# A DLRM tower on one core: one store for each chunk's gathered rows, and a re-ordered head

## The edit

The partitions of a chunk's gathered rows are laid out field by field (partition = field * 4 + group; before group * 32 + field), by another order of `ids`, `field_base` and `picks`. The four stores of 32 partitions, half of them issued by ScalarE in chunks 0 and 1, become one store of 128 partitions from SyncE. The spread over the zeroed tile, eight copies of 32 partitions and a memset, becomes two ANDs of 128 partitions with a new mask input. In the head ScalarE copies the weights also into PSUM, and VectorE takes their low parts from there, after both spreads and, for layer 2, after chunk 0's layer 0. The orders of pairs and gathers in chunks 0 to 2 are new.

```diff
-FIRST_MADE = {1: [2, 3, 6, 7, 0, 1, 4, 5], 2: [3, 1, 0, 4, 2]}
-FIRST_USE = {1: [2, 6, 3, 7, 1, 0, 4, 5], 2: [3, 0, 1, 4, 2]}
+FIRST_MADE = {1: [3, 2, 7, 6, 0, 1, 4, 5], 2: [1, 3, 0, 4, 2]}
+FIRST_USE = {1: [2, 3, 6, 7, 1, 0, 4, 5], 2: [3, 1, 0, 4, 2]}
+SECOND_MADE = [0, 2, 1, 3, 4, 5, 6, 7]
...
+        w_banks = {1: (0, 3), 2: (5, 8)}
+        w_psum = {n: banks[:, a:b, :].rearrange("p s n -> p (s n)")[:, 0:n_split[n]]
+                  .rearrange("p (t m) -> p t m", m=MAPS) for n, (a, b) in w_banks.items()}
...
-        def all_copies(j):
-
-            return bass.AP(tensor=scratch, offset=j * PER_GROUP * EMBED,
-                           ap=[[ROWS * COLS, CHUNKS], [COLS, FIELDS], [FIELDS * COLS, COPIES],
-                               [1, PER_GROUP * EMBED]])
-
-        def store_group(eng, c, s, j):
+
+        every_copy = bass.AP(tensor=scratch, offset=0,
+                             ap=[[ROWS * COLS, CHUNKS], [PER_GROUP * EMBED, 128], [FIELDS * COLS, COPIES],
+                                 [1, PER_GROUP * EMBED]])
+
+        def store_rows(c, s, eng):
 
             eng.dma_start(
-                all_copies(j)[c],
-                gathered[s][j * FIELDS:(j + 1) * FIELDS, :].unsqueeze(1)
-                .to_broadcast([FIELDS, COPIES, PER_GROUP * EMBED]),
+                every_copy[c],
+                gathered[s][:, :].unsqueeze(1).to_broadcast([128, COPIES, PER_GROUP * EMBED]),
             ).then_inc(scratch_written[s], 16)
...
-                for j in range(GROUPS // 2):
-                    store_group(sp, 0, 0, j)
-                sp.wait_ge(scratch_written[0], 16 * GROUPS)
+                store_rows(0, 0, sp)
+                sp.wait_ge(scratch_written[0], 16)
...
                 if starts_at_zero(c):
+                    gather_two(0, 1)
                     for g in [g for g in FIRST_MADE[1] if KIND[1][g] == "P"]:
                         take_low(1, c, s, g)
-                    pool.wait_ge(rows_ready, 3)
-                    pool.wait_ge(first_spread, 2)
-                    free_buffer(0, 0)
-                    stage_rows(2, 0)
-                    rows_there()
-                    gather_two(0, 2)
+                    gather_two(1, 2)
                     take_square_low(1)
-                    gather_two(2, 2)
+                    gather_two(3, 3)
                     take_low(2, c, s, 1)
-                    gather_two(4, 1)
+                    gather_two(6, 1)
                     take_low(2, c, s, 4)
-                    gather_two(5, 3)
+                    gather_two(7, 1)
                     free_buffer(1, 0)
                     stage_rows(3, 1)
                     return
 
-                begun = 0 if isinstance(c, int) and c == 1 else LEAD
+                begun = 0 if isinstance(c, int) and c <= 2 else LEAD
+                begins = 0 if isinstance(c, int) and c <= 1 else LEAD
                 take_low(1, c, s, 0)
-                if not begun:
+                if isinstance(c, int) and c == 1:
                     rows_there()
                 take_low(1, c, s, 3)
-                gather_two(begun, 2 - begun)
+                fed = 2 if begins else 1
+                gather_two(begun, fed - begun)
                 take_low(1, c, s, 4)
                 take_low(1, c, s, 7)
-                gather_two(2, 3)
+                gather_two(fed, 3)
...
-            for n in (1, 2):
-                nc.scalar.copy(wh[n][:, :, :], wraw[n]).then_inc(high_weights, 1)
-            for h in range(2):
-                act.wait_ge(first_gathered[h], 16 * PER_GROUP // 2)
-            for j in range(GROUPS // 2, GROUPS):
-                store_group(act, 0, 0, j)
+            nc.scalar.copy(wh[1][:, :, :], wraw[1]).then_inc(high_weights, 1)
+            nc.scalar.copy(w_psum[1], wraw[1]).then_inc(weights_in_psum, 1)
+            nc.scalar.copy(wh[2][:, :, :], wraw[2]).then_inc(high_weights, 1)
...
-                    act.wait_ge(gather_done[1], 16 * PER_GROUP)
-                    for j in range(GROUPS // 2, GROUPS):
-                        store_group(act, 1, 1, j)
-                    for g in (0, 1, 4, 5):
+                    for g in (0, 1, 4):
                         take_high(1, c, s, g)
                     copy_x(1, 1, 0)
+                    take_high(1, c, s, 5)
...
+
+            act.wait_ge(made["W"], 1)
+            nc.scalar.copy(w_psum[2], wraw[2]).then_inc(weights_in_psum, 1)
             pass_on0(0)
...
-                nc.vector.tensor_tensor(wl[n][:, :, :], wraw[n], wh[n][:, :, :],
+                dve.wait_ge(weights_in_psum, n)
+                nc.vector.tensor_tensor(wl[n][:, :, :], w_psum[n], wh[n][:, :, :],
                                         ALU.subtract).then_inc(low_weights, 1)
...
                 if first:
+                    make(2, c, s, 1)
                     make(2, c, s, 3)
-                    make(2, c, s, 1)
                     make(2, c, s, 0)
                     make(2, c, s, 4)
                     take_low(2, c, s, 0)
                     make(2, c, s, 2)
+                    dve.wait_ge(h1_ready, 2)
+                    layer1(1, 1, 0, SECOND_MADE[:1])
                     take_low(2, c, s, 2)
                     return
...
-                for j in range(GROUPS):
-                    rows, n = slice(j * FIELDS, (j + 1) * FIELDS), PER_GROUP * EMBED // 2
-                    copied = nc.vector.tensor_copy(
-                        spread[rows, (2 * j + h) * n:(2 * j + h + 1) * n], gathered[0][rows, h * n:(h + 1) * n])
-                copied.then_inc(first_spread, 1)
+                n = PER_GROUP * EMBED // 2
+                nc.vector.tensor_tensor(
+                    spread[:, :].bitcast(i32).rearrange("p (j h n) -> p j h n", h=2, n=n)[:, :, h, :],
+                    gathered[0][:, h * n:(h + 1) * n].bitcast(i32).unsqueeze(1).to_broadcast([128, GROUPS, n]),
+                    own_group[:, :].unsqueeze(2).to_broadcast([128, GROUPS, n]),
+                    ALU.bitwise_and).then_inc(first_spread, 1)
...
-            dve.wait_ge(cleared, 1)
+            dve.wait_ge(groups_loaded, 16)
             spread_out(0)
+            spread_out(1)
             take_weights_low(1)
-            spread_out(1)
-            take_weights_low(2)
             dve.wait_ge(xall_loaded[0], 16)
             layer0_first(0)
             layer0_first(1)
             dve.wait_ge(sq_high, 1)
             nc.vector.tensor_tensor(zsq[:, :], sqpart[:, :], sqhigh[:, :], ALU.subtract).then_inc(sq_low, 1)
+            take_weights_low(2)
```

More of the change, by code:

```diff
@@ L157, in wait, with dlrm_tower @@
         eng.wait_ge(semaphore, count)
-def dlrm_tower(nc, tables, ids, field_base, dense_t, w0a, w0b, w0sq, masks, picks,
+def dlrm_tower(nc, tables, ids, field_base, dense_t, w0a, w0b, w0sq, masks, picks, groups,
                w1_whole, w1_split, w2_whole, w2_split,
@@ L182, in dlrm_tower @@
         base_sb = sb("base_sb", [128, 1])
+        own_group = sb("own_group", [128, GROUPS], i32)
         rows_sb = sb("rows_sb", [128, CHUNKS * PER_GROUP], i32)
@@ L246, in dlrm_tower @@
                     [plow[m // PAIR][:, m % PAIR, :] for m in range(BLOCKS1)]]
+        banks = ctx.enter_context(nc.psum_tensor("banks", [128, 8, COLS], fp32))
         flat = pfull[:, :, :, :].rearrange("p s t n -> p (s t n)")
@@ L254, in dlrm_tower @@
         y_sb = whole[3][0:1, :, :].rearrange("p t n -> p (t n)")
-        banks = ctx.enter_context(nc.psum_tensor("banks", [128, 8, COLS], fp32))
         y0, y1, y2 = (banks[:, n, :] for n in range(3))
@@ L284, in dlrm_tower @@
         picks_loaded = sem("picks_loaded")
+        groups_loaded = sem("groups_loaded")
         first_gathered = [sem(f"first_gathered{h}") for h in range(2)]
-        cleared = sem("cleared")
         first_spread = sem("first_spread")
@@ L297, in dlrm_tower @@
         high_weights = sem("high_weights")
+        weights_in_psum = sem("weights_in_psum")
         low_weights = sem("low_weights")
@@ L377, in _ @@
             sp.dma_start(ids_sb[:, :], ids).then_inc(ids_loaded, 16)
+            sp.dma_start(own_group[:, :], groups).then_inc(groups_loaded, 16)
             sp.dma_start(pick, picks).then_inc(picks_loaded, 16)
@@ L403, in feed @@
                 block_free(0)
-                for j in range(GROUPS // 2 if first else GROUPS):
-                    store_group(sp, c, s, j)
-                sp.wait_ge(scratch_written[s], 16 * GROUPS * (turn + 1))
+                store_rows(c, s, sp)
+                sp.wait_ge(scratch_written[s], 16 * (turn + 1))
                 sp.dma_start(xall[s][:, :], every_field[c]).then_inc(xall_loaded[s], 16)
@@ L469, in free_buffer @@
             def free_buffer(s, turn):
-                pool.wait_ge(scratch_written[s], 16 * GROUPS * (turn + 1))
+                pool.wait_ge(scratch_written[s], 16 * (turn + 1))
             def chunk(c, s, turn, next_turn):
@@ L500, in chunk @@
                     return
-                begun = 0 if isinstance(c, int) and c == 1 else LEAD
```

(62 more changed lines are left out.)

## The program it belongs to

```python
# 1024 samples, 32 fields, 16 numbers a field
e = stack([tbl_f[ids[:, f]] for f in range(32)], axis=1)        # 1024 x 32 x 16
x0 = h = e
for i in range(3):                                              # three cross layers, 128 maps each
    z = (x0[:, :, None, :] * h[:, None, :, :]).reshape(B, F * G, E)
    y = relu(einsum('oc,bce->boe', W[i], z) + b[i])
    # layers 0 and 1: the first 64 maps are kept, the other 64 are the next h; layer 2 keeps all
xs = sum(concatenate(kept, axis=1), axis=2)                     # 1024 x 256
h = concatenate([xs, dense_ctx], axis=1)
h = maximum(h @ W_top1 + b_top1, 0); h = maximum(h @ W_top2 + b_top2, 0)
y = h @ W_top3
```

## The kernel as it stood

| | |
|---|---|
| time, median of 3 runs | 950.15 us (949.99 to 950.34) |
| profiled execution: time | 950.43 us |
| profiled execution: span | 948.6 us |
| TensorE busy | 931.6 us (98%) |
| VectorE busy | 897.3 us (95%) |
| ScalarE busy | 588.2 us (62%) |
| GpSimd busy | 749.0 us (79%) |
| granted TensorE clock | full speed in all 40 slices of the span |

### One profiled run, no edit

One profiled execution on the slowest core, in us unless ns is written; L12 is line 12 of the kernel. 1 busy time (PEld: TensorE's weight loads), 2 busy tenths in 40 slices (PEclk: granted clock), 3 DMA queues, 4 the chain that ended last, 5 costly groups with the idle time before them and its releaser, 6 DMA issues.

```text
span 948.6 us, 12043 instructions
## 1 busy us (share of the span) xinstructions
PE 931.6 (98%) x3188; PEld 598.5 (63%) x3188; DVE 897.3 (95%) x836; ACT 588.2 (62%) x708; POOL 749.0 (79%) x513
## 2 busy tenths in 40 slices
PE   6889999999999999999999999999999999999999
PEld 3456666666666666666666666666666666666665
DVE  4889999999999999999999999999999999999981
ACT  2566666566666656666665666666666666666654
POOL 6788888888888888888888888888888888876520
PEclk9999999999999999999999999999999999999999
DMA  6854553555345345535534553454455445445000
GB/s 207 324 165 177 195 179 125 186 193 187 129 183 189 132 167 190 193 122 183 192 131 166 190 195 135 169 196 139 154 190 195 132 171 191 152 148 188 1 1 0
DMA packets 44703, 153.24 MB, mean 162 GB/s; under 512 B 10024, under 2 KB 23208, under 8 KB 28297
## 3 DMA queue, kind: packets, MB, share of 16 engines
q1 hardware_dynamic: 34440, 148.05, 42.4%
q0 software_dynamic: 8192, 2.11, 2.2%
q10 hardware_dynamic: 2048, 2.82, 0.8%
HBM read 148.75 MB, written 4.20 MB: 161 GB/s over the span
## 4 chain that ended last, share of the span: by engine, by line
PE 93%; POOL 2%; issue 1%; ACT 0%; DVE 0%; POOLq 0%
PE banks L943 78%; PE banks L953 11%; PE banks L1046 1%; PE banks L967 1%; POOL plow L457 1%; POOL gathered L446 1%; PE banks L959 1%; PE banks L1054 0%; PE banks L969 0%; POOL zsq L464 0%; ACT kept L563 0%; ACT pfull L563 0%; ACT whole L729 0%; ACT parts L624 0%; DVE parts L804 0%
## 5 line engine op out<-in xcount | busy, mean ns | idle before, releaser
L457 POOL TENSOR_TENSOR plow<-pfull,phigh 128x1024 fp32r<-128x1024 f32 x192 | 456.3, 2392 | 95.0 <-ACT phigh L585 89.8
L446 POOL DMA_INDIRECT gathered<-in_tables,rows_now x256 | 247.1, 965 | 65.6 <-issue 53.6
L943 PE MATMUL banks<-whole,w_whole 128*128 128x512 f32 x640 | 295.7, 592 | 2.7 <-DVE whole L767 2.7
L585 ACT CAST phigh<-pfull 128x1024 fp32r<-128x1024 f32 x192 | 201.3, 1048 | 101.1 <-DVE pfull L767 98.5
L585 ACT CAST dhigh<-banks 128x1024 fp32r<-128x1024 f32 x160 | 162.3, 1014 | 142.2 <-DVE banks L767 138.5
L767 DVE TENSOR_TENSOR pfull<-xsh,banks 128x1024 f32<-128x1024 f32 x192 | 232.7, 1213 | 0.0
L767 DVE TENSOR_TENSOR banks<-xsh,banks 128x1024 f32<-128x1024 f32 x160 | 196.0, 1225 | 5.9 <-ACT banks L563 4.7
L767 DVE TENSOR_TENSOR whole<-xsh,banks 128x1024 f32<-128x1024 f32 x160 | 194.2, 1214 | 4.2 <-ACT banks L563 4.2
L776 DVE TENSOR_TENSOR dlow<-banks,dhigh 128x1024 fp32r<-128x1024 f32 x160 | 194.8, 1217 | 3.5 <-ACT dhigh L585 3.5
L943 PE MATMUL banks<-phigh,w_high 128*128 128x512 f32 x384 | 189.5, 493 | 2.3 <-POOL plow L457 2.3
L943 PEld LDWEIGHTS banks<-whole,w_whole 128*128 128x128 f32 x640 | 120.5, 189 | 108.5 <-issue 95.5
(11 more groups left out here) (67 smaller groups left out, 631.9 us busy)
## 6 DMA issues: line engine op xcount, KB each, us to landing
xsh<-x_scratch SPq DMA_DIRECT2D x128, 1024.0 KB, 6.2
xall<-x_scratch SPq DMA_DIRECT2D x31, 256.0 KB, 3.0
gathered<-in_tables,rows_now POOLq DMA_INDIRECT x256, 5.3
x_scratch<-gathered SPq DMA_DIRECT2D x124, 32.0 KB
wt_sb<-in_wt SPq DMA_DIRECT2D x2, 512.0 KB
pfull<-in_w_split ACTq DMA_DIRECT2D x1, 768.0 KB, 4.9
pfull<-in_w_split ACTq DMA_DIRECT2D x1, 640.0 KB, 6.0
w_whole<-in_w_whole ACTq DMA_DIRECT2D x1, 384.0 KB, 6.7
```

The source lines that it names most:

```text
L446: pool.indirect_dma_start(out=gathered[s][:, n * EMBED:(n + 1) * EMBED], out_offset=None, in_=tables, in_offset=bass.IndirectOffsetOnAxis( ...
L457: nc.gpsimd.tensor_tensor(plow[k][:, :, :], pfull[:, k, :, :], phigh[k][:, :, :], ALU.subtract).then_inc(low["P"], 1)
L585: nc.scalar.copy((phigh if kind == "P" else dhigh)[k][:, :, :], full).then_inc(high[kind], 1)
L943: done = nc.tensor.matmul(y, w, z, start=start and m == 0, stop=stop and m == len(terms) - 1)
```

## Measured

Run time stayed within half a per cent, down by 0.29%.

The changed kernel took 947.52 us (median of 8 runs, 947.31 to 948.06), the kernel before 950.22 us in the same comparison (median of 8, 949.99 to 951.19). The ratio is 0.9971, 95% interval 0.9961 to 0.9981: faster by 2.7 us, 0.29%, with 946.9 us forecast. The profiled execution took 947.88 us with a span of 946.1 us (before 950.43 and 948.6).

A forecast was written before the change was run, and what follows sets the result against it. TensorE, busy at full clock from 100 to 900 us, sets the pace, so only the start can gain: 2.1 us there plus about 1.2 us of TensorE's waits is 3.3, 950.15 - 3.3 = 946.9 us, range 945.2 to 949.0.

The forecast's parts named there:

- the head and the new order of chunk 0's layer 1: Start of the kernel: earlier second spread and first P pair made before first W pair, 2.1 us forward together.
- regrouped gathers and chunk 1's early first pair: First 80 us: they take about 1.2 of the 6.6 us TensorE waits for whole pairs and low parts.
- Full stretches stay as they are: 100 to 900 us: TensorE busy all 800 us at full clock, its matmuls unchanged, so it keeps the pace.
- The second spread of chunk 0's rows over the zeroed tile ends 1.1 us earlier: Head: one AND ahead of the weights' subtraction ends about 1.1 us earlier, and with it picks, layer 0 and h1.
- The gather is no longer stretched: Head: gather beside the subtraction took 2.52 us instead of about 0.95; stretching goes, chunk 1's rows asked some 2 us earlier.
- the first P pair: Chunk 0's layer 1: made before the first W pair, it brings GpSimd's low parts 1.1 us forward.
- One store instead of four: Chunks from 100 to 900 us: worth nothing, since TensorE sets the pace and its matmuls are left alone.
- The rival forecast for it: Every chunk: the one store lands later, loads come late, 0.1 us a chunk, ending near 953 us; slower given 0.03.

## Review

### Why the prediction was right in its total and wrong in its parts

The time lay in the range, 0.6 us above the forecast. The forecast was 2.1 us from the head and the new order of chunk 0's layer 1 (two steps of 1.1 us, added up as 2.1), and 1.2 us from regrouped gathers and chunk 1's early first pair. Measured, in the profiled executions, was about 0.3 us from the first and 2.5 us from the second. That the total came close is luck: one part was 1.8 us too large and the other 1.3 us too small.

The main cause of the gain is that two engines that feed TensorE were freed in the stretch from chunk 0's layer 2 to chunk 1's end (42 to 72 us).

- VectorE used to stand idle for 1.7 us, waiting for ScalarE's high part of the last pair of chunk 0's layer 2. Now it makes chunk 1's first pair in that time, and ScalarE makes that high part ahead of the kept rows of layer 1. With both put back the wait was 1.7 us again and the kernel took 949.02 instead of 947.52 us: 1.5 us.
- GpSimd used to put three gathers ahead of chunk 1's first low part and two ahead of its third; now it is one each. With GpSimd's old order put back TensorE waited 1.35 and 0.82 us for these low parts, and the kernel took 948.52 us: 1.0 us.

From VectorE's first pair of chunk 0's layer 2 to layer 0 of chunk 2 the kernel before took 32.24 us and the changed one 29.70, a gain of 2.54 us; put back singly, the two parts took 1.59 and 1.07 us of it away; both together were not put back. The split of the stretch agrees: up to VectorE's second W pair of chunk 1 it took 17.79 us before and with VectorE's part put back, 16.18 us in the changed kernel and with GpSimd's part put back; behind it 14.45 us before, 14.59 with GpSimd's part put back, 13.52 and 13.50 in the two others. So the two account for the 2.54 us, as 1.61 and 0.93. The whole gain is 2.7 us. A fallen clock in chunk 0 doesn't explain the two costs in time: among runs with a mean granted clock of 1.0 the medians were 947.43 us for the changed kernel, 948.92 with VectorE's part put back and 948.42 with GpSimd's.

Point by point:

- Full stretches stay as they are: right. TensorE was busy all 800 us from 100 to 900 us, with 2754 matmuls instead of 2755.
- The second spread of chunk 0's rows over the zeroed tile ends 1.1 us earlier, and with it TensorE's picks and layer 0: mis-sized. The rows had landed by 15.16 us before the change, when their store was issued. In the changed kernel the AND started at 15.66 us, behind a wait for its rows, and won only by its length, 0.43 instead of 0.92 us: two of the eight gathers ahead of it took 1.24 and 1.13 us instead of about 0.94 to 0.95, 0.5 us together. Nor could more have been used: TensorE's products that pick the rows ran without a break from 14.16 for 4.48 us in the changed kernel. With the early pair and ScalarE's order put back the AND ran from 15.07 to 15.49 us, 1.1 us ahead of the old spread's end as forecast, yet layer 0 of chunk 0 began no earlier than before (19.73 against 19.69 us), as its picks began only at 14.64. The picks stand behind the head's six dummy products, which started there at 6.31 us and took 8.49 us, and in the changed kernel at 7.03 and took 7.29. So the step that failed is that the picks come forward with the spread. In the profiled execution layer 0 of chunk 0 began 0.44 us earlier than before; in the profiled executions of the other kernels with this same head it began from 0.9 us earlier to 0.3 later.
- The gather is no longer stretched: right. Beside the old subtraction of SBUF operands a gather took 2.52 us; beside the one that reads PSUM it took 0.94, and chunk 1's last gather started 2.0 us earlier (23.45 instead of 25.48), its store 2.1 us earlier (28.81 instead of 30.90). What this alone is worth wasn't run.
- In chunk 0's layer 1, the first P pair (the kind with a low part from GpSimd) made ahead of the first W pair brings 1.1 us: the main step that failed. GpSimd's low parts did start 1.56 us earlier. But TensorE then stood idle for 2.23 instead of 1.10 us, its granted clock fell to 0.50, which is 1.2 of 2.4 GHz, from 28 to 31 us, and the four matmuls of the first pair took 2.97 instead of 1.95 us. From layer 0 of chunk 0 to that of chunk 1 it took 21.39 us, as before (21.38). With two more dummy products in the gap the clock stayed full and it took 20.35 us, with the time at 947.07 us; with the old order it took 21.26 us, with the time at 947.90 us. In the traces the gain was there, and the clock took it; in the times less of it is seen, as the kernel's three runs with a mean clock of 1.0 took 947.43 us. By the Trainium skill, TensorE: Matmul & The Clock Gate, section "What's actually happening", the throttled clock is the default and activity releases it. The traces agree in part: there was no fall behind the idle stretches of 1.10 and 1.09 us with the old order, and there was one behind three of the five idle stretches of 2.22 to 2.23 us with the new order.
- 1.2 us of TensorE's waits in the first 80 us, from the regrouped gathers and chunk 1's early first pair: right in that these two carried it, too small by half, with 2.5 us measured. I summed TensorE's waits and took a share. VectorE's 1.7 us idle was in the trace and would have given the larger part: up to chunk 1's second W pair VectorE set the pace. TensorE's own waits mislead here. With the pairs of chunk 0's layer 2 in their old order TensorE waited 1.85 us again, yet the kernel took 947.82 us, 0.3 us more, as it would have waited for VectorE a little later.
- One store instead of four: worth nothing that the traces show. From chunk 1's store to the issue of the load behind it took 2.18 us before (30.90 to 33.08) and 2.23 us after (28.81 to 31.04). The store wasn't put back alone in a run. The rival forecast for it, 0.1 us a chunk and an end near 953 us, was added to the time before without the gain in the head; with that gain it would have been near 950 us.

### What to carry to other kernels

When TensorE waits now for one feeder and now for another, find the feeder that works nearly without a break through that stretch and look for its idle time: here 1.68 us of VectorE's idle time were worth 1.61 us, while a wait of 1.85 us of TensorE between two waits for VectorE cost 0.3 us. An order that gets a slow path started earlier by letting TensorE idle longer can be paid back in its clock; two dummy products in the gap kept it full here.

### What the runs showed of the hardware

Whether the clock fell behind the same gap varied. In 5 of the 8 runs of the changed kernel the mean clock was 0.998, in 3 it was 1.0. Of six traces with the new order of layer 1, three had the fall and three had not: behind gaps of 2.22 to 2.23 us it fell where layer 0 of chunk 0 began at 19.25, 19.21 and 18.81 us, and didn't where it began at 19.98 and 19.73; the sixth had the gap filled. With the fall from there to layer 0 of chunk 1 took 21.38 to 21.39 us, without 20.35 to 20.37: 1.0 us. The runs of the changed kernel differed by less, median 947.74 us with a mean of 0.998 and 947.43 with 1.0. In the traces layer 0 of chunk 1 too began at 40.19 to 40.64 with the fall and at 40.08 and 40.35 without, as the executions without it had begun later. That the fall came with an earlier start would fit this, but why it comes is open.

A gather that started while VectorE ran an instruction with two SBUF inputs ended 0.8 us after that instruction: the weights' subtraction ended at 15.76 us and the gather of 14.05 at 16.57; in the changed kernel the AND ran from 12.97 to 13.40 and the gather of 13.09 ended at 14.22. Started just ahead of such an instruction it wasn't slowed: with the early pair and ScalarE's order put back the gather started at 12.80, the AND at 12.86, and the gather took 0.95 us. The Trainium skill, SBUF — State Buffer, section "Summary: rules for kernel authors", says that where VectorE has two SBUF inputs and the GpSimd instruction reads SBUF, the one that issues second is fully blocked until the first has finished. The traces agree where the gather came second. Where VectorE came second they don't: the AND at 12.86 took 0.43 us beside a gather that ran to 13.75, no longer than elsewhere.
